# A histogram of all edges, moved from the gather stage to the first attention, in 16 double-buffered chunks

### What does this kernel compute?

```python
e = leaky_relu(a_src[src] + a_dst[dst], negative_slope=0.2)
ee = jnp.exp(e - segment_max(e, dst, M)[dst])
denom = segment_sum(ee, dst, M)
msg = h[src] * (ee / (denom[dst] + 1e-16))[:, :, None]
agg = segment_sum(msg, dst, M)
```

### Which lines change?

The chunk size `HC` becomes 128 (16 chunks), with two buffers of planes and two of words. Eight instructions of 512 columns build a chunk's planes in place of 32 of 256, and one shift does the four words. One chunk follows each of the first eight units of the attention, two each of three more steps, and two come after the first slab of edges is ready. The buffers lie in a new arena that later holds `gs`, `num`, two of the row buffers and `dparts`; so the gathers, the row loads and `dparts` wait for the last chunk. Some PSUM banks are swapped to make room for the accumulator.

```diff
-HC = 256
+HC = 128
+CHUNKS_AT = (1, 1, 1, 1, 1, 1, 1, 1, 2, 2, 2, 2)
...
+        gs = behind(RB * EB * FS).rearrange("p (a j f) -> p a j f", a=RB, j=EB)
+        code_words = [arena[:, CODES * (k + 1):CODES * (k + 2)] for k in range(2)]
...
             pool.wait_ge(sem("table_s_out"), 16)
+            pool.wait_ge(sem("planes_used"), NHC)
             for n in range(NBLK):
...
+            def histogram(c):
+                if c == 0:
+                    pe.wait_ge(sem("cm_xc"), NQ)
+                    mm(count_acc, zeros[:, 0:P], zeros[:, 0:P], start=True, stop=False)
+                pe.wait_ge(sem("planes_made"), 8 * (c + 1))
+                for q in range(HC // 2):
+                    ins = mm(count_acc, codes[c % 2][:, 0, q, :], codes[c % 2][:, 1, q, :],
+                             start=False, stop=False, skip_group_check=True)
+                ins.then_inc(sem("planes_used"), 1)
...
             def keys_dealt(u):
+                if u >= 1:
+                    for c in chunks_in(u - 1):
+                        histogram(c)
...
+            for c in chunks_in(len(CHUNKS_AT) - 2):
+                histogram(c)
             channel_major("ln1", lambda: None)
...
             row_turn(0)
+            for c in chunks_in(len(CHUNKS_AT) - 1):
+                histogram(c)
...
             d_gather(0)
             ffn0_of(0, 1)
-            histogram(0)
             d_gather(1)
...
-                if n + 1 < NHC:
-                    histogram(n + 1)
...
+            def digit_planes(c):
+                digit_words(c)
+                dve.wait_ge(sem("words_made"), 5 * c + 5)
+                if c >= 2:
+                    dve.wait_ge(sem("planes_used"), c - 1)
+                w4 = words[:, c % 2, :, :].rearrange("p (d h) n -> p d h n", h=2)
+                for w in range(8):
+                    V.tensor_scalar(planes[c % 2][:, :, :, :, w], w4, abs(6 - w), 0x40404040,
+                                    ALU.logical_shift_left if w <= 6 else ALU.logical_shift_right,
+                                    ALU.bitwise_and).then_inc(sem("planes_made"), 1)
...
             def between0(u, late):
+                if late and u < len(CHUNKS_AT) - 1:
+                    for c in chunks_in(u):
+                        digit_planes(c)
...
             edges_ready(0)
+            for c in chunks_in(len(CHUNKS_AT) - 1):
+                digit_planes(c)
...
-            digit_planes(0)
             edges_ready(1)
...
-                if n + 1 < NHC:
-                    digit_planes(n + 1)
```

More of the change, by code:

```diff
@@ L40 @@
 REST = -(-(GC + CC + EC) // GC)
-HC = 256
+HC = 128
 NHC = EC // HC
+CODES = 2 * 16 * HC
+CHUNKS_AT = (1, 1, 1, 1, 1, 1, 1, 1, 2, 2, 2, 2)
+assert sum(CHUNKS_AT) == NHC
 NV = NODES // 2
@@ L182, in metaformer @@
         rsc = sb("rsc", [P, 2, 512])
-        b2rest = rsc[0:3, 0, 0:(NE0 + 1) * C]
-        b2parts = rsc[0:3, 1, 0:(NE0 + 1) * C * 3 // 2].bitcast(BF16).rearrange("p (k n) -> p k n", k=3)
+        words = rsc[:, :, :].bitcast(I32).rearrange("p a (k n) -> p a k n", n=HC)
         wg = sb("wg", [P, NE1])
@@ L195, in metaformer @@
         sq = sb("sq", [P, NT, C])
-        num = sb("num", [P, 2, NT, FV])
+        bias_at = sq[0:3, :, :].rearrange("p t c -> p (t c)")
+        b2rest = bias_at[:, 0:(NE0 + 1) * C]
+        b2parts = bias_at[:, 512:512 + (NE0 + 1) * C * 3 // 2].bitcast(BF16).rearrange("p (k n) -> p k n", k=3)
         red = sb("red", [P, 8, NT])
@@ L205, in metaformer, with behind @@
         big = sb("big", [P, 12800])
-        oute = sb("oute", [P, NT, NE0, C])
-        wide = oute[:, :, :, :].rearrange("p t e c -> p (t e c)")
+        arena = sb("arena", [P, 3 * CODES])
+        wide = arena[:, 0:2 * CODES]
+        oute = wide.rearrange("p (t e c) -> p t e c", t=NT, e=NE0)
+        at = [2 * CODES]
+        def behind(n):
+            at[0] += n
+            return arena[:, at[0] - n:at[0]]
+        num = behind(2 * NT * FV).rearrange("p (a t f) -> p a t f", a=2, t=NT)
+        gs = behind(RB * EB * FS).rearrange("p (a j f) -> p a j f", a=RB, j=EB)
+        hiT01 = behind((RH - 1) * EB * P // 2).bitcast(BF16).rearrange("p (a n) -> p a n", a=RH - 1)
+        dparts = behind(NPART * NVT * HEADS).bitcast(BF16)\
+            .rearrange("p (k t u h) -> p k t u h", k=NPART, t=NVT, u=2)
+        assert at[0] <= 3 * CODES
         Ys = [wide[0:C, 4096 * k:4096 * (k + 1)].rearrange("p (g b n) -> p g b n", g=2, b=B) for k in range(2)]
@@ L216, in metaformer @@
         one_v = big[:, 0:EB * NV // 2].bitcast(BF16)
-        code_words = big[:, half:half + 2 * 16 * HC]
-        planes = code_words.bitcast(I32).rearrange("p (d n h w) -> p d n h w", d=2, h=2, w=8)
-        codes = code_words.bitcast(FP8).rearrange("p (d q m) -> p d q m", d=2, m=P)
+        code_words = [arena[:, CODES * (k + 1):CODES * (k + 2)] for k in range(2)]
+        planes = [a.bitcast(I32).rearrange("p (d n h w) -> p d h n w", d=2, h=2, w=8) for a in code_words]
+        codes = [a.bitcast(FP8).rearrange("p (d q m) -> p d q m", d=2, m=P) for a in code_words]
         dealt = big[:, 4096:4608].rearrange("p (k n) -> p k n", k=2)
@@ L226, in metaformer @@
                                                                      for k in range(RING - 8)]
-        words = wide[:, NT * NE0 * C - 4 * HC:].bitcast(I32).rearrange("p (k n) -> p k n", k=4)
         ob = big[:, 4096:6144]
@@ L239, in metaformer @@
         ebi = big[:, 8192:12288].bitcast(I32).rearrange("p (a n) -> p a n", a=2)
-        live, key2 = wide[:, 2 * EC:3 * EC], wide[:, 3 * EC:]
+        live, key2 = big[:, 2 * EC:3 * EC], big[:, 3 * EC:4 * EC]
         dec = sb("dec", [P, 2, GC])
@@ L258, in metaformer @@
         last = sb("last", [P, FS])
-        gs = sb("gs", [P, RB, EB, FS])
-        hiT01 = sb("hiT", [P, RH - 1, EB * P], BF16)
-        hot_at = half + 2 * 16 * HC
+        hot_at = half
         hiT = [hiT01[:, 0, :], hiT01[:, 1, :], big[:, hot_at:hot_at + EB * P // 2].bitcast(BF16)]
         gd = hiT01[:, 0, 0:2 * RB * EB * FD].bitcast(F32).rearrange("p (a j f) -> p a j f", a=RB, j=EB)
-        dparts = sb("dparts", [P, NPART, NVT, 2, HEADS], BF16)
         tmask = sb("tmask", [P, EB, SLOT // HEADS])
@@ L330, in chunks_before, with y_bank, turn_bank, chunks_in @@
             return NQ * ("ln0", "ln1", "ln2").index(stage)
+        def y_bank(L):
+            return 5 if L == "c0" else 6
+        def turn_bank(stage, k):
+            return ((4, 7) if stage == "ln1" else (6, 7))[k % 2]
+        def chunks_in(u):
+            made = CHUNKS_AT[0:u + 1]
+            return range(sum(made) - (made[-1] if u < len(CHUNKS_AT) else 0), sum(made)) if u < len(CHUNKS_AT) else ()
         def units_before(L):
@@ L363, in row_turned @@
             return PS[0:b - a, (4, 7)[k], 0:P // 2].bitcast(BF16)
-        count_acc = PS[:, 5, 0:P]
+        count_acc = PS[:, 6, 0:P]
         count_turned = PS[:, 5, P:2 * P]
@@ L442, in _ @@
             sp.wait_ge(sem("rows_out"), 16)
+            sp.wait_ge(sem("planes_used"), NHC)
             for n in range(RH):
@@ L637, in channel_major @@
                     act.wait_ge(sem("cm_turned"), chunks_before(stage) + k + 1)
-                    src = PS[:, 6 + k % 2, :]
+                    src = PS[:, turn_bank(stage, k), :]
                     dst = xq[:, 512 * k:512 * (k + 1)]
@@ L674, in pixel_softmax @@
                                                  .rearrange("c (j h) n -> c h j n", h=2)[:, h, :, :],
-                                                 PS[half_rows(h), 6, 0:2 * P].rearrange("p (j n) -> p j n", n=P),
+                                                 PS[half_rows(h), y_bank(L), 0:2 * P].rearrange("p (j n) -> p j n", n=P),
                                                  ACT.Copy, scale=scale).then_inc(sem("att_yv"), 1)
@@ L685, in _ @@
                 act.wait_ge(sem("c0_mmade"), h + 1)
-                nc.scalar.copy(MT[:, 8 * h:8 * (h + 1), :], PS[:, 6 + h, :].rearrange("p (b n) -> p b n", n=C))\
+                nc.scalar.copy(MT[:, 8 * h:8 * (h + 1), :], PS[:, (4, 7)[h], :].rearrange("p (b n) -> p b n", n=C))\
                     .then_inc(sem("c0_mt"), 1)
@@ L707, in _, with count_copy @@
             row_copy(0)
+            def count_copy(k, dst, src):
+                act.wait_ge(sem("counts"), k + 1)
+                nc.scalar.copy(dst, src).then_inc(sem("counts_copied"), 1)
+            count_copy(0, pairs[:, 0, :], count_acc)
             def edge_exps(i, b):
@@ L728, in expert_out @@
                                PS[:, 6 + m % 2, 0:NE0 * C]).then_inc(sem("oute_made"), 1)
-            def count_copy(k, dst, src):
-                act.wait_ge(sem("counts"), k + 1)
-                nc.scalar.copy(dst, src).then_inc(sem("counts_copied"), 1)
             def ffn0_of(g, outputs):
@@ L747, in _ @@
             for n in range(NBLK):
-                if n == NHC:
-                    count_copy(0, pairs[:, 0, :], count_acc)
                 edge_exps(n, n % 2)
@@ L754, in _ @@
                     message_part(n, n % 2, k)
```

(62 more changed lines are left out.)

### What does the profiler show before the change?

One profiled execution on the slowest core, in us unless ns is written; L12 is line 12 of the kernel. 1 busy time (PEld: TensorE's weight loads), 2 busy tenths in 40 slices (PEclk: granted clock), 3 DMA queues, 4 the chain that ended last, 5 costly groups with the idle time before them and its releaser, 6 DMA issues.

```text
span 835.5 us, 10653 instructions
## 1 busy us (share of the span) xinstructions
PE 571.4 (68%) x3792; PEld 365.1 (44%) x3792; DVE 508.6 (61%) x1515; ACT 255.6 (31%) x623; POOL 195.7 (23%) x228
## 2 busy tenths in 40 slices
PE   3577893851174677697774976406668299999997
PEld 2344552640054566596553655402536163333332
DVE  5987649940037554676724458499754846676655
ACT  2433212200031201212122232101343656565753
POOL 3000000477518133323826430030000610000000
PEclk8677565565556666868885557558579659999999
DMA  7000000200011000000101110013000000000000
GB/s 191 16 1 1 0 13 1 69 8 8 7 22 19 15 5 18 18 15 17 19 16 21 30 17 14 3 25 54 0 1 1 0 1 1 1 13 1 13 10 16
DMA packets 25029, 14.66 MB, mean 18 GB/s; under 512 B 13854, under 2 KB 22261, under 8 KB 24717
## 3 DMA queue, kind: packets, MB, share of 16 engines
q1 hardware_dynamic: 20364, 12.46, 6.2%
q0 software_dynamic: 4608, 1.48, 2.3%
HBM read 12.16 MB, written 1.71 MB: 17 GB/s over the span
## 4 chain that ended last, share of the span: by engine, by line
PE 51%; DVE 25%; issue 13%; ACT 5%; another core or an unknown queue 3%; DMA 1%; POOL 0%; ACTq 0%; SPq 0%; DVEq 0%; POOLq 0%
PE PS L1033 9%; PE PS L1210 8%; PE PS L1242 6%; DVE big L1672 4%; PE PS L1059 4%; DVE big L1734 2%; PE PS L928 2%; PE PS L919 2%; PE PS L901 2%; PE PS L1047 2%; PE PS L891 2%; PE PS L880 2%; PE PS L1016 2%; PE PS L1142 1%
## 5 line engine op out<-in xcount | busy, mean ns | idle before, releaser
L555 POOL DMA_INDIRECT gs<-table_s_dram,idx x144 | 163.6, 1136 | 170.0 <-DVE val L1638 128.7
L1033 PE MATMUL PS<-big 128*128 128x128 fp8e4 x1024 | 95.8, 261 | 89.8 <-issue 78.1
L1033 PEld LDWEIGHTS PS<-big 128*128 128x128 fp8e4 x1024 | 81.8, 120 | 104.5 <-issue 91.2
L1672 DVE TENSOR_SCALAR big<-oute 128x256 int32<-128x256 int32 x256 | 59.1, 408 | 49.0 <-PE PS L1033 41.3
L1973 DVE TENSOR_TENSOR big<-big,PS 128x512 f32<-128x512 f32 x88 | 56.0, 681 | 38.1 <-PE PS L1221 36.3
L1617 DVE TENSOR_TENSOR rsc<-PS,tmask 128x320 f32<-128x320 f32 (+4 forms) x18 | 8.0, 443 | 106.4 <-PE PS L1004 90.7
L1210 PE MATMUL PS<-xq,keys 64*128 64x512 f32 x256 | 70.8, 637 | 0.7 <-ACT big L806 0.5
L806 ACT ACTIVATE big<-PS,cols 128x512 f32<-128x512 f32 x88 | 53.7, 690 | 39.9 <-PE PS L1210 39.9
L1059 PE MATMUL PS<-w,xn 128*128 128x64 f32 x256 | 56.9, 396 | 0.0
L1059 PEld LDWEIGHTS PS<-w,xn 128*128 128x128 f32 x256 | 51.3, 297 | 6.3 <-issue 5.4
L722 ACT ACTIVATE xn<-PS,cols 128x512 f32<-128x512 f32 x32 | 22.0, 688 | 93.4 <-PE PS L1047 71.4
(11 more groups left out here) (323 smaller groups left out, 981.2 us busy)
## 6 DMA issues: line engine op xcount, KB each, us to landing
hiT<-rows_dram SPq DMA_DIRECT2D x12, 256.0 KB, 3.2
gs<-table_s_dram,idx POOLq DMA_INDIRECT x144
big<-in_L_ffn_edge_index_dram SPq DMA_DIRECT2D x1, 2048.0 KB, 12.4
big<-rows_dram SPq DMA_DIRECT2D x6, 256.0 KB
xq<-in_x_dram SPq DMA_DIRECT2D x2, 512.0 KB, 6.7
keys<-in_L_ffn_W_dram SPq DMA_DIRECT2D x2, 512.0 KB, 6.8
out_dram<-big SPq DMA_DIRECT2D x8, 128.0 KB, 2.5
dst_all<-in_L_ffn_W_dram SPq DMA_DIRECT2D x1, 512.0 KB, 10.3
```

What stands on the lines that cost most here:

```text
L555: nc.gpsimd.indirect_dma_start(gs[:, n % RB, j, :], None, table_s, bass.IndirectOffsetOnAxis(idx_s[:, c:c + 1], axis=0)).then_inc(sem(f"ro ...
L1033: ins = mm(count_acc, codes[:, 0, q, :], codes[:, 1, q, :], start=False, stop=False, skip_group_check=True)
L1672: V.tensor_scalar(planes[:, d, :, h, w], words[:, 2 * d + h, :], abs(6 - w), 0x40404040, ALU.logical_shift_left if w <= 6 else ALU.logical ...
```

### How fast was the old version?

| What | Before |
|---|---|
| time, median of 3 | 713.76 us (712.66 to 715.47) |
| span of the profiled execution | 835.5 us |
| TensorE busy in it | 571.4 us (68%) |
| VectorE busy | 508.6 us (61%) |
| ScalarE busy | 255.6 us (31%) |
| GpSimd busy | 195.7 us (23%) |
| share of "issue" on the chain that ended last | 13% |

### Did it help?

Change in run time: +1.8%.

The kernel after the change takes 724.27 us (723.08 to 726.70, four runs), against 713.40 us (712.66 to 715.47, four runs) before. The medians differ by 10.9 us, 1.5%; the ratio on record, from the fast runs of both, is 1.0178, with a 95% interval of 1.0127 to 1.0228. It is slower.

What follows compares the result with a forecast made beforehand. The prediction took the gather stage to be bound by a serial hand-over of chunks between VectorE's planes and TensorE's counting. With 89 us less and 67 us more, 22 us gained, it forecast 692 us, range 664 us to 720 us.

Steps and rivals of the forecast that it cites:

- The removed work: Gather stage: faster early blocks and the wait ahead of the first one save 85 us to 95 us, 89 us in the sum.
- eight early blocks: Gather stage: the eight blocks were to fall from about 21 us to 10 us each.
- The 21 us: Early block's time before the change; planes, counting and digit words were taken in series, roughly 20 us a chunk.
- The 10 us: Early block's time after the change, as for blocks without a chunk: 100 us for ten.
- The added work: Ahead of all gathers: 16 half chunks lengthen the early stages by 55 us to 75 us, 67 us in the sum.
- 80 us of counting: TensorE, early stages: about 80 us of counting fills some idle time, of which the attention has only 14 us on TensorE.
- Bound by a serial hand-over: Gather stage: VectorE's planes and TensorE's counting alternate through a single buffer without overlap, 160 us to 170 us for eight chunks.
- the gaps before counting matmuls: Gather stage trace: 78.1 us of issue gaps, mostly taken as belonging to the profiled execution, none counted as gain.
- the gathers' 128.7 us of waiting: Gather stage: GpSimd's gathers need 163.6 us for 18 blocks but idle 128.7 us behind VectorE's values.
- The way to the other side: Early stages: slow-clocked TensorE counting holds back attention, 103 us added against 89 us saved, ending at 728 us; slower 0.19.

### Why was the prediction wrong?

The main cause, outright: the change put 16 times 5.08 us of digit words and planes, 81 us, into VectorE's in-order queue ahead of the gathers, where VectorE was already 100 us of 131 us busy, and this moved the first gather from 156.8 us to 225.9 us, 69.1 us later. What it freed in the gather stage (from the first gather to the fold that follows the last scatter) was only 53.9 us: the stage fell from 251.9 us to 198.0 us. The kernel took 724.27 us instead of 713.40 us, a ratio on record of 1.0178 (1.0127 to 1.0228).

- **The removed work, forecast as 85 us to 95 us, 89 us in the sum: the step that failed.** It measured 53.9 us. The prediction let eight early blocks fall from about 21 us to 10 us each. From the first block's values to the ninth's, a block took 16.5 us before (186.32 us to 318.08 us) and takes 11.8 us after (246.55 us to 340.88 us). That gives 37 us; the lead-in from first gather to first values gave 9 us, and the stretch behind 8 us.
- **Both ends of that fall were mis-sized.** The 21 us came of putting the digit words in series with planes and counting, at about 20 us a chunk; in the kernel before they were built while TensorE still counted, and from one chunk's planes to the next was 17.7 us where it was seen (191.42 us to 209.10 us). The 10 us were right as a mean over blocks without a chunk, but the last five blocks carry no expert work and go at about 5 us, the others at nearly 12 us, and all eight early blocks are of the others.
- **No more than 67 us could be freed there at all.** The gathers alone, without any wait, need 184.6 us of the 251.9 us. After the change they do not bind either: they end 8 us ahead of the last block's values, and the chain of waits runs through the experts' matmuls for 43% of the stage.
- **The added work, forecast as 55 us to 75 us, 67 us in the sum: right in size, but for the wrong engine, so in part by luck.** It measured 69.1 us. The forecast let 80 us of counting fill TensorE's 14 us of idle time and lengthen the stretch by the rest. VectorE's queue sets it: with the counting matmuls left out of the changed kernel, the time stayed at 726.19 us, with the first gather at 228.9 us; with the planes left out and the counting kept, it fell to 690.04 us, with the first gather at 180.8 us, 24 us later than before the change.
- **"Bound by a serial hand-over" was half of it.** Planes and counting did hand over in turn, but the planes also held up GpSimd: a gather that takes 0.94 us took 7.05 us when a chunk of planes was being built, and so the gathers were 195.6 us busy instead of 140.6 us. These two chains, the hand-over and the lengthened gathers, ended at about the same time in the kernel before. Without the counting, which ends the hand-over, it took 711.65 us, a ratio on record of 0.9998 (0.9967 to 1.0030). With the planes of seven chunks replaced by reductions, which let the gathers through, it took 714.91 us, ratio 1.0052 (1.0013 to 1.0091). Without planes and counting it took 656.88 us.
- **What the first trace hid.** The profiled execution that the forecast was read from spanned 835.5 us against a time of 713.76 us. The prediction rightly counted none of the gaps before counting matmuls as gain, but it took the gathers' 128.7 us of waiting from the same trace as slack. In a second profile of the same kernel, which spans 711.5 us, the gathers never wait once they have begun, and they head the chain of waits.
- **The way to the other side** was named with 728 us, near the measured time, but for another reason: a low clock at which TensorE's counting holds back the attention. From 38 us to 115 us the mean granted clock was 0.63 before and 0.77 after the change. The counting raised it: with the planes alone it was 0.59.

On the shared port, the Trainium skill, "GPSIMD Engine Reference", section Specifications, says that GpSimd shares its SBUF interfaces with VectorE, with contention from instructions in a two-port mode or with two SBUF inputs. The trace agrees that there is contention: 7.05 us for a gather during the planes. The Trainium skill, "VectorE: DVE Perf Modes", section "The perf-mode tier table", lists `tensor_scalar` on float32 data in SBUF in a double mode and `tensor_reduce` in the single mode only. The reductions agree in effect, since gathers took 0.94 us beside them. The planes are int32 with a strided output and took 0.92 ns a column, and their mode shows in no row here, so that a two-port mode is what held the gathers up is not shown.

What stays open: how much either of the two chains before the change is longer than the other. Taking away either made the kernel no faster, and the reductions were 1 us a chunk longer than the planes. An estimate from the traces: from the ninth block's values to the last block's took 81.6 us before, and 76.0 us to 77.6 us in the three kernels whose last gather is done 8 us or more ahead of the last values (the one after the change, the one without planes and counting, the one with reductions), so the gathers' chain was some 4 us to 6 us the longer.

### What carries over to other kernels?

Work moved into a stage costs what the engine that sets that stage's pace has to do for it; idle shares of the other engines buy nothing, as leaving out all the counting showed. Work taken out of a stage frees no more than the distance to that stage's next floor, and a floor of equal rank can hide behind the chain that is seen: before forecasting a gain, add up each engine's unshortened work in the stage, here 184.6 us of gathers in 252 us, and look at what the blocks carry besides the work that is taken out, here the experts' matmuls. And compare the profiled span with the timed run first: where they differ by 17%, the waits in that trace belong to another execution.

### What did the runs show of the hardware that was not expected?

- VectorE instructions that build planes in a row of 32 keep a GpSimd gather standing for the whole row (7.0 us to 8.1 us), not only for one instruction. Reductions in their place, in rows of the same length, leave it at 0.94 us.
- Doubling a plane instruction's columns did not make them cheaper: 32 of 256 columns take 7.36 us, 230 ns each, and eight of 512 columns take 3.77 us, 471 ns each. The output is strided in both.
- Counting matmuls between the attention's float32 matmuls raised the mean granted clock from 0.63 to 0.77 (38 us to 115 us); with the planes alone it was 0.59, with the counting alone 0.92. In five executions whose attention holds neither it was 0.59 to 0.70, so it varies by that much without any edit to this stretch.
- One profiled execution of the kernel before was 124 us longer than another one of the same kernel, with gaps of up to 2.54 us before single counting matmuls while gathers ran.
